# Query-key weights stored with q and k columns side by side, output weight loaded in two pieces

## What was changed

The query-key weight is laid out as [input block, column group, q or k, 256 columns] in SBUF and to match in DRAM, where it was [q or k, input block, 1024 columns]. A load of one group then writes runs of 512 bf16 elements (1 KB) where it wrote 256 (512 B). The number of loads and their places stay. The output weight comes in two loads of 512 columns, issued at f = 1 and 3 of the first block, instead of four of 256 columns at f = 1 to 4; TensorE's wait for it counts to 32 instead of 64.

```diff
--- before.py
+++ after.py
@@ -175,7 +175,7 @@
     nc = bass.Bass("TRN2", target_bir_lowering=False)
 
     x_in = nc.dram_tensor("x_in", [T, DM], F32, kind="ExternalInput").ap()
-    w_qk = nc.dram_tensor("w_qk", [4, 128, 2, 8, 256], F32, kind="ExternalInput").ap()
+    w_qk = nc.dram_tensor("w_qk", [4, 128, 8, 2, 256], F32, kind="ExternalInput").ap()
     w_v = nc.dram_tensor("w_v", [2, 128, 8, 512], F32, kind="ExternalInput").ap()
     w_out = nc.dram_tensor("w_out", [128, 8, DM], F32, kind="ExternalInput").ap()
     gab_in = nc.dram_tensor("gab_in", [128, G_END], F32, kind="ExternalInput").ap()
@@ -195,7 +195,7 @@
         wr = sb("wr", [128, 4, 512], BF16)
         wd = sb("wd", [128, 4, 512], BF16)
         ws = sb("ws", [128, 4, 512], BF16)
-        wqk = sb("wqk", [128, 2, 8, DM], BF16)
+        wqk = sb("wqk", [128, 8, 4, 2, 256], BF16)
         wv = sb("wv", [128, 8, DM], BF16)
         wo = sb("wo", [128, 8, DM], BF16)
 
@@ -335,6 +335,10 @@
 
             eng.wait_ge((s_na if by_act(which, t) else s_n)[which], DONE[which, t])
 
+        def wqk_at(which, i, f):
+
+            return wqk[:, i, f // 2, "qk".index(which), f % 2 * 128:f % 2 * 128 + 128]
+
         def xs(t):
             return x_sb[:, t % XSLOTS, :]
 
@@ -400,7 +404,7 @@
                 if b == 0 and f % 2 == 0:
                     te.wait_ge(s_wl[f // 2], 16)
                 for i in range(8):
-                    mm = te.matmul(bank(d), wqk[:, 0, i, f * 128:f * 128 + 128], ln2t[:, i, :],
+                    mm = te.matmul(bank(d), wqk_at("q", i, f), ln2t[:, i, :],
                                    start=i == 0, stop=i == 7)
                 mm.then_inc(s_piece, 1)
 
@@ -408,7 +412,7 @@
                 d = ("k", b, f)
                 empty_bank(d)
                 for i in range(8):
-                    mm = te.matmul(bank(d), wqk[:, 1, i, f * 128:f * 128 + 128], ln2t[:, i, :],
+                    mm = te.matmul(bank(d), wqk_at("k", i, f), ln2t[:, i, :],
                                    start=i == 0, stop=i == 7)
                 mm.then_inc(s_piece, 1)
 
@@ -527,7 +531,7 @@
                     te.wait_ge(s_wl[0], 16)
                 c = slice(h * 256, h * 256 + 256)
                 for i in range(8):
-                    mm = te.matmul(bank(d)[:, c], wqk[:, "qk".index(which), i, f * 128:f * 128 + 128],
+                    mm = te.matmul(bank(d)[:, c], wqk_at(which, i, f),
                                    ln2t[:, i, c], start=i == 0, stop=i == 7, skip_group_check=True)
                 if h == 1:
                     mm.then_inc(s_piece, 1)
@@ -614,7 +618,7 @@
                 pv(b, 2)
                 te.wait_ge(s_aev, 4 * b + 2)
                 if b == 0:
-                    te.wait_ge(s_wo, 64)
+                    te.wait_ge(s_wo, 32)
                 for t in range(4 * b, 4 * b + 4):
                     out_tile(t)
                 for kind, t in FFN_D[b]:
@@ -999,8 +1003,7 @@
         @block.gpsimd
         def _(g):
             def load_qk(i):
-                o = i * 256
-                g.dma_start(out=wqk[:, :, :, o:o + 256], in_=w_qk[i]).then_inc(s_wl[i], 16)
+                g.dma_start(out=wqk[:, :, i], in_=w_qk[i]).then_inc(s_wl[i], 16)
 
             def load_v(i):
                 o = i * 512
@@ -1070,16 +1073,16 @@
             load_qk(3)
             load_v(1)
             def load_wo(i):
-                o = i * 256
-                g.dma_start(out=wo[:, :, o:o + 256], in_=w_out[:, :, o:o + 256]).then_inc(s_wo, 16)
+                o = i * 512
+                g.dma_start(out=wo[:, :, o:o + 512], in_=w_out[:, :, o:o + 512]).then_inc(s_wo, 16)
 
             for b in range(NB):
                 for f in range(8):
                     if f >= 1:
                         scale_p(b, f - 1)
 
-                    if b == 0 and 1 <= f < 5:
-                        load_wo(f - 1)
+                    if b == 0 and f in (1, 3):
+                        load_wo(f // 2)
                     if b == 0 and f >= 6:
                         halves("n1", f - 2)
                     if b > 0:
@@ -1231,7 +1234,7 @@
 
     wqkv = np.asarray(L0_attn_W_qkv, np.float32).reshape(8, 128, 3, DM).transpose(1, 2, 0, 3)
     wqk_in = np.ascontiguousarray(
-        wqkv[:, 0:2].reshape(128, 2, 8, 4, 256).transpose(3, 0, 1, 2, 4))
+        wqkv[:, 0:2].reshape(128, 2, 8, 4, 256).transpose(3, 0, 2, 1, 4))
     wv_in = np.ascontiguousarray(wqkv[:, 2].reshape(128, 8, 2, 512).transpose(2, 0, 1, 3))
     wout = np.ascontiguousarray(
         np.asarray(L0_attn_W_out, np.float32).reshape(8, 128, DM).transpose(1, 0, 2))
```

## What the kernel has to compute

```python
# x: (8, 2048, 1024) f32
x = x + 0.5 * ffn(layernorm(x))      # complex linear, weights unfolded from G1, G2
x = x + attn(layernorm(x))
x = x + 0.5 * ffn(layernorm(x))

def attn(x):                         # 16 heads of 64, chunks of 64 tokens
    q, k, v = split_heads(x @ W_qkv)             # W_qkv: 1024 x 3072
    attn = softmax(causal_mask(q @ k.T * D**-0.5))    # within each chunk
    out = attn @ v
    cum_k, cum_v = exclusive cumulative sums over chunks of chunk means of k, v
    out = out + sigmoid(q . cum_k * D**-0.5) * cum_v * 0.5
    return merge_heads(out) @ W_out              # W_out: 1024 x 1024
```

## The kernel as it stood

| | |
|---|---|
| median of 3 runs | 365.9 us (365.51 to 368.72) |
| the profiled execution's own time | 366.12 us |
| its span (slowest core) | 364.6 us; all cores 362.3 to 364.6 |
| granted TensorE clock | 0.987 to 1.0 on the cores |
| PE busy | 341.3 us (94%) |
| DVE, ACT, POOL busy | 245.9, 192.1, 199.5 us |
| software queue of GpSimd | 14640 packets, 8.56 MB, 19.4% of 16 DMA engines |
| packets of all queues | 79371, of which 60384 under 512 B |
| issue to landing, median | query-key 23.1 us, value 25.9 us, output weight 22.3 us |

### One profiled run, no edit

The page is one execution under the profiler, slowest core; times in us unless marked ns, Lnnn a source line. Parts: engine busy times, 40 slices in busy tenths (PEclk is TensorE's granted clock), DMA queues, the critical chain, the costliest instruction groups (busy, mean ns, idle before and its releaser), DMA issues.

```text
span 364.6 us, 8505 instructions; the slowest of 8 cores (362.3 to 364.6 us)
## 1 busy us (share of the span) xinstructions
PE 341.3 (94%) x2748; PEld 164.9 (45%) x2792; DVE 245.9 (67%) x436; ACT 192.1 (53%) x373; POOL 199.5 (55%) x151
## 2 busy tenths in 40 slices
PE   4598799998999999999999999999999999999995
PEld 3455544444444444444444444444444444445442
DVE  3977687578544876684496867685396564685886
ACT  1875356445743655489233655479332658444450
POOL 3796159835211786669600786749700565830391
PEclk9999999999999999999999999999999999999999
DMA  6999999999857323316806292313607221324147
GB/s 179 290 199 159 152 145 166 111 177 139 174 67 223 67 55 57 59 30 74 103 17 243 45 182 51 74 31 59 115 2 259 40 50 31 74 43 175 31 98 278
DMA packets 79371, 41.23 MB, mean 113 GB/s; under 512 B 60384, under 2 KB 74976, under 8 KB 79328
## 3 DMA queue, kind: packets, MB, share of 16 engines
q1 hardware_dynamic: 64544, 31.87, 41.0%
q0 software_dynamic: 14640, 8.56, 19.4%
q10 hardware_dynamic: 144, 0.26, 0.2%
HBM read 26.16 MB, written 8.39 MB: 95 GB/s over the span
## 4 chain that ended last, share of the span: by engine, by line
PE 88%; DVE 4%; issue 3%; DMA 2%; POOL 1%; ACT 1%; DVEq 0%; SPq 0%; ACTq 0%; POOLq 0%
PE D L370 21%; PE D L422 15%; PE D L392 15%; PE D L411 15%; PE D L403 14%; DMA x_sb<-x_in 2%; PE D L530 1%; PE PVt L443 1%; PE SS L443 1%; DVE x_sb L832 1%; PE PVt L489 1%; POOL stage L1022 1%; PE PVt L455 1%; PE PVt L502 1%; PE SS L502 1%
## 5 line engine op out<-in xcount | busy, mean ns | idle before, releaser
L1022 POOL TENSOR_SCALAR stage<-x_sb,negm,rstd 128x1024 bf16<-128x1024 f32 x39 | 46.5, 1193 | 76.8 <-ACT rstd L651 75.6
L1027 POOL TENSOR_TENSOR x_sb<-x_sb,bias_sb 128x1024 f32<-128x1024 f32 x32 | 75.3, 2354 | 21.0 <-ACT stage L672 17.3
L1042 POOL TENSOR_TENSOR P<-P,smr 128x512 bf16<-128x512 bf16 x32 | 33.3, 1042 | 51.4 <-DVE smr L921 51.3
L422 PE MATMUL D<-wv,ln2t 128*128 128x512 bf16 x249 | 59.0, 379 | 0.7 <-issue 0.5
L403 PE MATMUL D<-ln2t,wqk 128*128 128x512 bf16 x232 | 56.1, 379 | 1.1 <-ACT kT L743 0.8
L411 PE MATMUL D<-ln2t,wqk 128*128 128x512 bf16 x232 | 55.2, 380 | 1.3 <-issue 1.3
L392 PE MATMUL D<-wo,qT 128*128 128x512 bf16 x248 | 54.8, 379 | 1.3 <-issue 0.8
L636 ACT ACTIVATE junk<-x_sb,negm 128x1024 bf16<-128x1024 f32 x28 | 32.2, 1148 | 20.4 <-DVE negm L813 20.4
L743 ACT CAST kT<-D 128x512 bf16<-128x512 f32 x32 | 18.7, 585 | 41.5 <-PE D L411 40.3
L392 PEld LDWEIGHTS D<-wo,qT 128*128 128x128 bf16 x256 | 24.8, 98 | 29.8 <-issue 0.2
L422 PEld LDWEIGHTS D<-wv,ln2t 128*128 128x128 bf16 x256 | 24.7, 98 | 29.4
(11 more groups left out here) (120 smaller groups left out, 465.4 us busy)
## 6 DMA issues: line engine op xcount, KB each, us to landing
x_sb<-x_in SPq DMA_DIRECT2D x16, 512.0 KB, 8.4
y_out<-x_sb SPq DMA_DIRECT2D x15, 512.0 KB, 3.2
wqk<-w_qk POOLq DMA_DIRECT2D x4, 1024.0 KB, 23.1
wv<-w_v POOLq DMA_DIRECT2D x2, 1024.0 KB, 25.9
wo<-w_out POOLq DMA_DIRECT2D x4, 512.0 KB, 22.3
bias_sb<-bias_in SPq DMA_DIRECT2D x1, 512.0 KB, 8.5
PT<-P SPq DMA_TRANSPOSE x32, 2.5
lnf<-stage SPq DMA_TRANSPOSE x28, 3.1
```

Of the source, the lines that this page charges most:

```text
L422: mm = te.matmul(bank(d), ln2t[:, i, i4 * 128:i4 * 128 + 128], wv[:, i, half * 512:half * 512 + 512], start=i == 0, stop=i == 7)
L1022: g.tensor_scalar(stage[:, k % 3, :], xs(t), negm[:, m:m + 1], rstd[:, m:m + 1], ADD, MULT).then_inc(s_n[which], 1)
L1027: g.tensor_tensor(xs(t), xs(t), bias_sb[:], ADD).then_inc(s_b1 if which == "n1" else s_b3, 1)
L1042: g.tensor_tensor(p3, p3, smr[:, u % 2].unsqueeze(2).broadcast_to((128, 8, 64)), MULT).then_inc(s_pn, 1)
```

## On the chip

Run time went up by 1.4%.

The changed kernel takes 371.78 us (median of 4 runs, 370.95 to 372.04) where the kernel before takes 365.96 us: the ratio is 1.014, with a 95% interval of 1.0106 to 1.0173. It is slower, outside the predicted range. The profiled span is 370.5 us on the slowest core, 367.5 to 370.5 on all.

The account below looks back on a forecast made before the run. The prediction took TensorE to bound the kernel, 341.3 of 364.6 us busy at the full granted clock. Its sum was 365.9 - 0.25 (GpSimd issues) - 0.25 (DMA relief) = 365.4 us, range 363.9 to 366.7.

Parts of the forecast that it names:

- the sum: Whole-kernel forecast: 365.9 us less 0.25 us and 0.25 us, giving 365.4 us.
- Nothing waits for the output weight: TensorE's waits hold none on a weight load; output weight there near 88 us, before its use at 96.9.
- Each load lands ahead of its first use: Weight loads issued from 5.7 to 36.9 us land about 23 us later, each before its first use.
- The relief: DMA engines, full from 6 to 45 us, get half as many packets for two thirds of the weights: 0 to 1 us.
- the shorter issues: GpSimd: four loads each drop about 0.23 us; only that at 19.95 us counts, so 0.2 to 0.3 us reaches the end.
- Larger packets take a bigger turn: Slow side: x tiles or transposes at 8 to 40 us land a microsecond or two later: 367.5 us; slower by over 1%: 0.03.

## Afterwards

### Why the prediction was wrong

The prediction was 365.4 us, range 363.9 to 366.7, within 1% with a chance of 0.93. The kernel took 371.78 us against 365.96 us. The step that failed: as no engine waits for the output weight, its loads had no term in the sum. What they do to the transposes beside them was put at nothing, and it cost 7.4 us.

**The main cause.** The output weight's loads write runs of 1 KB in place of 512 B, and share the DMA engines with SyncE's transposes of P (the scaled exponentials of the scores) in equal turns. In 68 to 76 us the two queues passed 1514 packets each before the change and 777 and 779 after it. The scores of a block go through in eight units with five P buffers. The third transpose of P, that of unit 2, held SyncE 11.68 us instead of 5.67, and landed 20.2 us after its issue instead of 15.0. The exponential of unit 7, which reuses its buffer, waited 6.8 us for it, the eviction of v came behind that in the scalar engine's order, and TensorE stood idle 5.5 us at the chunk sums, which read v (3.0 to 5.5 us on the eight cores). Its granted clock fell in that stretch or soon behind it on all eight cores and was 0.83 over 80 to 100 us on the slowest, where it had been 1.00. Two kernels show the cause from both sides. With the same two loads at the same places but runs of 512 B the changed kernel took 364.56 us. With the loads untouched but eight P buffers, so that nothing waits for the late transpose, it took 364.75 us. The granted clock of 80 to 100 us was 1.00 in the latter.

**Nothing waits for the output weight.** This step failed in what it asked. The output weight was indeed there before its use, and no wait on it appears after either. But a transfer that nobody waits for can still delay one that somebody does, and the prediction never looked at the transposes that share the engines with the output weight in 50 to 90 us. The kernel before was already on the edge there. The transpose of unit 2 was issued at 64.29 us and took 15.0 us to land, so at 79.3 us, and the exponential of unit 7 ran at 81.31 us: some 2 us were left.

**Each load lands ahead of its first use.** The slowest core's list had no wait on a query-key load, and the prediction took that for all. On five of the other cores TensorE waited 0.7 to 1.6 us for the second one, as here on core 2:

```profile
43.67 1.89 PE L403 MATMUL D<-ln2t,wqk 128*128 128x512 bf16 x8 [1.16 <-DMA wqk<-w_qk]
```

**The relief is worth 0 to 1 us, and the shorter issues 0.25 us.** That the query-key half would gain was right, and the size was short. The issue shrank from 1.17 to 0.90 us, the software queue's share in 6 to 45 us fell from 82.5% to 72.5%, and with the query-key layout alone the kernel took 364.57 us, 1.7 us less than the 366.29 us beside it. The sum had 0.5 us. Two things make it up. The first full query matmul started 1.1 us earlier on the mean of the eight cores (on the core that had been the slowest at 42.83 instead of 44.37 us). How much of that is the relief and how much the issues was not measured. And TensorE's product with v had a gap in the kernel before, which the prediction did not look at:

```profile
88.73 0.35 PE L502 MATMUL SS<-PT,v_sb 64*64 64x64 bf16 x20
89.97 0.29 PE L502 MATMUL SS<-PT,v_sb 64*64 64x64 bf16 x12 [0.89 <-issue]
```

Seven of the eight cores had such a gap, of 0.3 to 0.9 us, 0.6 us on the mean of the eight. With the query-key layout alone it was gone on all. The list of waits calls it "issue", and it is no wait for a transpose: the program waits for the transposes ahead of all 32 of these matmuls, and the gap comes after 20 of them. What held TensorE there was not shown. A late load of instructions would fit: on this core the packet of an instruction queue starts in 87 to 88 us, on the one core without a gap in 85 to 86 us.

**Larger packets take a bigger turn: 367.5 us.** This was the named way to the slow side, and its mechanism is what happened, but it was placed at 8 to 40 us on x tiles and early transposes, and priced at about 2 us. The transposes of P after 50 us were hit, and the output weight's half alone cost 7.4 us (373.7 against 366.29 us). The chance of 0.03 for slower by over 1% had no look at that stretch behind it. The two halves add up: -1.7 and +7.4 make +5.7 us, and +5.8 us was measured.

**What stays open.** With the output weight's 1 KB runs in four loads of 512 KB the changed kernel took 366.66 us, and 367.48 us with these four issued in pairs at the two places of the large ones, against 371.78 us for two loads of 1 MB. In the two kernels with four loads TensorE's idle stretch at the chunk sums was at most 2.2 us and its clock fell on one core of eight in each. So load size or shape adds to run length, and issue time does not explain it. Why a large load of long runs slows the other queue more was not found.

### What to carry to other kernels

When a background load gets longer runs, ask which transfers of the other queue run at the same time and who waits for those: with equal turns, each of its packets pays for the length of yours. Count the packets of each queue in the stretch; equal counts, as the 1514 and 1514 here, point to equal turns. Read the slack of small transfers by their issue-to-landing time in that stretch and not over the kernel, and ask for the waits of more than the slowest core. Before a gap is put down to a wait, look whether the program has a wait at that place. One more buffer on the waiting side can make the contention harmless, as eight P buffers did here.

### What the runs showed of the hardware

- While both queues had work, they passed nearly equal numbers of packets whatever their length, here in 68 to 76 us: 1514 and 1514 (512 B weight packets), 777 and 779 (1 KB), 1579 and 1587 (512 B again), 803 and 847 (1 KB in four loads). The weight bytes in those 8 us stayed at 0.76 to 0.80 MB, so the shorter packets cost the loads nothing there, and the transposes moved 0.37 to 0.39 MB beside the short ones, 0.18 to 0.21 beside the long ones.
- A transpose of P that lands late held SyncE as well: 11.68 us for one instruction, at most 5.67 and at least 1.19 us on the slowest core before the change, so the transposes behind it started late.
- In an idle stretch of 5.5 us, 81.8 to 87.4 us on the slowest core, TensorE's granted clock fell: it was 0.91 in 85 to 86 us and 0.50 from 86 to 92 us, the lower of its two levels (1.2 and 2.4 GHz). TensorE had been at work again since 87.4 us, so the clock cost time behind the idle stretch too:

```profile
85.00:90.00 5.00, 2.63 (x20) 1.11 (x21) 1.31 (x3) 3.47 (x6) 3.03 (x3) 0.58 1.18 174
90.00:95.00 5.00, 5.00 (x20) 1.96 (x20) 3.84 (x7) 0.00 (x0) 1.38 (x2) 0.73 0.50 84
```

- An issue of GpSimd for 1 MB of the query-key weight, the first left out, took 1.17 to 1.19 us with runs of 512 B and 0.90 to 0.92 us with runs of 1 KB. One for 1 MB of the output weight took 1.20 and 0.94 us.
